# A recurrent stage in fp32 products in place of products of fp16 halves

## The edit

The recurrent weights stay in fp32, in a tile of their own. Each gate slot of a half takes two products, of the fp32 weights with the fp32 rows of h where VectorE wrote them, in place of eight, of two weight parts with two parts of h over two blocks of 128. The scaling and splitting of the weights, the fp16 parts of h and the scales in ScalarE's and VectorE's operations go. Cut to its core:

```diff
         HOT = TILES * 128
         work = sb("work", [128, GATH + HOT + HOT + HOT // 2])
         wihT = sb("wihT", [128, 2, 4 * D])
-        w16 = sb("w16", [128, 2, 2, 4 * D], F16)
+        whhT = sb("whhT", [128, 2, 4 * D])
         ident = sb("ident", [128, 128])
         ones = sb("ones", [128, 128])
         smallT = sb("smallT", [128, 24])
         biasT = sb("biasT", [128, 8])
-        wtop = sb("wtop", [128, 1])
-        expo_f = sb("expo_f", [128, 1])
-        expo_i = sb("expo_i", [128, 1], I32)
-        up_i = sb("up_i", [128, 1], I32)
-        down_i = sb("down_i", [128, 1], I32)
-        seed_i = sb("seed_i", [128, 1], I32)
         units_i = sb("units_i", [1, 3, SLOTS], I32)
         groups_i = sb("groups_i", [1, 1], I32)
 
         xproj = arena[:, 0:8 * N].rearrange("p (s k c) -> p s k c", s=8, k=KS)
         stage_w = [arena[:, i * 8 * D:(i + 1) * 8 * D].rearrange("p (m d) -> p m d", m=8) for i in range(2)]
-        whhT = arena[:, 16 * D:24 * D].rearrange("p (a g) -> p a g", a=2)
-        wmag = arena[:, 24 * D:32 * D]
 
         gath = [work[:, t * TILES * ROW:(t + 1) * TILES * ROW].rearrange("p (i r) -> p i r", i=TILES) for t in range(3)]
         onehot = work[:, GATH:GATH + HOT].rearrange("p (i n) -> p i n", i=TILES)
...
-                w_flat = whhT.rearrange("p a g -> p (a g)")
-                dve.wait_ge(wt_copied, 8)
-                dve.scalar_tensor_tensor(out=wmag, in0=w_flat, scalar=-1.0, in1=w_flat, op0=ALU.mult, op1=ALU.max).then_inc(wmag_ready, 1)
-                dve.wait_ge(wmag_ready, 1)
-                dve.tensor_reduce(wrow[:, :], wmag, AX.X, ALU.max).then_inc(wrow_ready, 1)
-                dve.wait_ge(wrow_psum, 1)
-                dve.tensor_reduce(wtop1[:, :], wrow_p, AX.X, ALU.max).then_inc(wtop1_ready, 1)
-                dve.wait_ge(wtop_psum, 1)
-                chain = stepper(wscale_step, 7, 0)
-                chain(dve.tensor_scalar(wtop[:, :], wtop_p, 2.0 ** -60, None, ALU.max))
-                chain(dve.tensor_copy(expo_f[:, :], wtop[:, :].bitcast(I32)))
-                chain(dve.tensor_scalar(expo_i[:, :], expo_f[:, :], 2.0 ** -23, None, ALU.mult))
-                chain(dve.tensor_copy(expo_f[:, :], expo_i[:, :]))
-                chain(dve.tensor_scalar(up_i[:, :], expo_f[:, :], -2.0 ** 23, 267 * 2.0 ** 23, ALU.mult, ALU.add))
-                chain(dve.tensor_scalar(seed_i[:, :], expo_f[:, :], -2.0 ** 23, 282 * 2.0 ** 23, ALU.mult, ALU.add))
-                chain(dve.tensor_scalar(down_i[:, :], expo_f[:, :], 2.0 ** 23, -28 * 2.0 ** 23, ALU.mult, ALU.add))
-                up = up_i[:, :].bitcast(F32)
-                for a in range(2):
-                    dve.tensor_scalar(w16[:, 0, a, :], whhT[:, a, :], up, None, ALU.mult).then_inc(w16_ready, 1)
-                for a in range(2):
-                    dve.wait_ge(w16_ready, a + 1)
-                    dve.scalar_tensor_tensor(out=w16[:, 1, a, :], in0=whhT[:, a, :], scalar=up, in1=w16[:, 0, a, :],
-                                             op0=ALU.mult, op1=ALU.subtract).then_inc(w16_ready, 1)
                 logits(0, 0)
                 run_maxima(0, 0)
                 split_maxima(0, 0)
...
-            RESTART = 11
-
-            def phases(eng, step, seeds, reset, check, ahead=None, redo=None):
+            RESTART = 7
...
-                    if seeds is None:
+                    if seeds is None and groups > 1:
...
-                run(WARM, KS, 5, lambda s: s + 1, 0, 0, None)
+                run(WARM, KS, 5, lambda s: s if reads else s + 1, 0, 0, None)
...
-                    pe.matmul(bank[q][:, 0:378], w16[:, 0, 0, 0:128], w16[:, 0, 0, 0:378], start=True, stop=True
+                    pe.matmul(bank[q][:, 0:378], whhT[:, 0, 0:128], whhT[:, 0, 0:378], start=True, stop=True
                               ).then_inc(banks_open, 1)
-                    pe.matmul(bank[2 + q][:, 0:126], w16[:, 0, 0, 0:128], w16[:, 0, 0, 0:126], start=True, stop=True
+                    pe.matmul(bank[2 + q][:, 0:126], whhT[:, 0, 0:128], whhT[:, 0, 0:126], start=True, stop=True
                               ).then_inc(banks_open, 1)
 
-                def products(q, dest, slots, part, ca, cb, final):
+                def products(q, dest, slots, rows, ca, cb):
                     for s in slots:
                         m = SLOT_GATE[s]
-                        for wpart in range(2):
-                            for kk in range(2):
-                                last = pe.matmul(dest[:, s - slots[0], ca:cb], w16[:, wpart, kk, 128 * m:128 * m + 128],
-                                                 h16[q][:, part, kk, ca:cb], start=False,
-                                                 stop=final and s == slots[-1] and wpart == 1 and kk == 1,
-                                                 skip_group_check=True)
+                        for kk in range(2):
+                            last = pe.matmul(dest[:, s - slots[0], ca:cb], whhT[:, kk, 128 * m:128 * m + 128], rows[:, kk, :],
+                                             start=False, stop=s == slots[-1] and kk == 1, skip_group_check=True)
                     return last
 
-                def step(n, row_out, k, lo, then):
+                def step(n, row_in, k, lo, then):
                     for q in range(2):
                         a, b, ca, cb = span(q, lo)
+                        rows = hrow(row_in, a, b)
                         pe.wait_ge(ifg_seeded[q], n + 1)
                         pe.sem_inc(waited4, 1)
-                        pe.wait_ge(h1_ready[q], n + 1)
+                        if isinstance(n, int) and n == 0:
+                            pe.wait_ge(zeroed, 4)
+                        else:
+                            pe.wait_ge(h32_ready[q], n)
                         pe.sem_inc(waited4, 1)
-                        products(q, ifg_p[q], range(2, 8), 0, ca, cb, False)
-                        pe.wait_ge(h2_ready[q], n + 1)
-                        pe.sem_inc(waited4, 1)
-                        products(q, ifg_p[q], range(2, 8), 1, ca, cb, True).then_inc(ifg_psum[q], 1)
+                        products(q, ifg_p[q], range(2, 8), rows, ca, cb).then_inc(ifg_psum[q], 1)
                         pe.wait_ge(o_seeded[q], n + 1)
                         pe.sem_inc(waited4, 1)
-                        products(q, o_p[q], range(2), 0, ca, cb, False)
-                        products(q, o_p[q], range(2), 1, ca, cb, True).then_inc(o_psum[q], 1)
+                        products(q, o_p[q], range(2), rows, ca, cb).then_inc(o_psum[q], 1)
...
-                down = down_i[:, :].bitcast(F32)
-                up = seed_i[:, :].bitcast(F32)
-
                 def seed_ifg(q, k, lo):
                     a, b, ca, cb = span(q, lo)
                     act.activation(ifg_p[q][:, :, ca:cb],
                                    xproj[:, 2:8, bass.ds(k, 1), a - lo:b - lo].rearrange("p s k c -> p s (k c)"),
-                                   ACT.Copy, scale=up).then_inc(ifg_seeded[q], 1)
+                                   ACT.Copy).then_inc(ifg_seeded[q], 1)
...
-                        act.activation(g[:, 2:6, :], ifg_p[q][:, 0:4, ca:cb], ACT.Sigmoid, scale=down).then_inc(act_done[q], 1)
-                        act.activation(g[:, 6:8, :], ifg_p[q][:, 4:6, ca:cb], ACT.Tanh, scale=down).then_inc(act_done[q], 1)
+                        act.activation(g[:, 2:6, :], ifg_p[q][:, 0:4, ca:cb], ACT.Sigmoid).then_inc(act_done[q], 1)
+                        act.activation(g[:, 6:8, :], ifg_p[q][:, 4:6, ca:cb], ACT.Tanh).then_inc(act_done[q], 1)
                         act.wait_ge(o_psum[q], n + 1)
-                        act.activation(g[:, 0:2, :], o_p[q][:, :, ca:cb], ACT.Sigmoid, scale=down).then_inc(th_ready[q], 1)
+                        act.activation(g[:, 0:2, :], o_p[q][:, :, ca:cb], ACT.Sigmoid).then_inc(th_ready[q], 1)
...
-                    dve.tensor_scalar(o_p[q][:, :, ca:cb],
-                                      xproj[:, 0:2, bass.ds(k, 1), a - lo:b - lo].rearrange("p s k c -> p s (k c)"),
-                                      up, None, ALU.mult).then_inc(o_seeded[q], 1)
+                    dve.tensor_copy(o_p[q][:, :, ca:cb],
+                                    xproj[:, 0:2, bass.ds(k, 1), a - lo:b - lo].rearrange("p s k c -> p s (k c)")).then_inc(o_seeded[q], 1)
...
-                    dve.scalar_tensor_tensor(out=h16[q][:, 0, :, ca:cb], in0=o, scalar=H_UP, in1=t,
-                                             op0=ALU.mult, op1=ALU.mult).then_inc(h1_ready[q], 1)
                     dve.tensor_tensor(hrow(row_out, a, b), o, t, ALU.mult).then_inc(h32_ready[q], 1)
-
-                def make_h2(q, n, row_out, lo):
-
-                    a, b, ca, cb = span(q, lo)
-
-                    dve.wait_ge(h32_ready[q], n + 1)
-                    dve.scalar_tensor_tensor(out=h16[q][:, 1, :, ca:cb], in0=hrow(row_out, a, b), scalar=H_UP,
```

(39 more changed lines are left out.)

## The program it belongs to

```python
def _lstm(x, W_ih, W_hh, b_ih, b_hh):
    x_proj = jnp.einsum('btd,gd->btg', x, W_ih) + b_ih + b_hh
    h0 = jnp.zeros((x.shape[0], W_hh.shape[1]), x.dtype)
    c0 = jnp.zeros_like(h0)

    def step(carry, xp):
        h, c = carry
        gates = xp + h @ W_hh.T
        i, f, g, o = jnp.split(gates, 4, axis=-1)
        c = jax.nn.sigmoid(f) * c + jax.nn.sigmoid(i) * jnp.tanh(g)
        h = jax.nn.sigmoid(o) * jnp.tanh(c)
        return ((h, c), h)
    ...
lstm_out = _lstm(x, W_ih, W_hh, b_ih, b_hh)
logits = jnp.einsum('bth,lh->btl', lstm_out, W_lin) + b_lin
g = (argmax of logits, 0 or 1)[..., None]
w = g * lstm_out
inc = jnp.cumsum(w, axis=1)
result = 2.0 * lstm_out + (inc - w) * fw_att + (inc[:, -1:, :] - inc) * bw_att
```

## Baseline

| | |
|---|---|
| device time, median of 3 runs | 948.52 us (944.19 to 949.37) |
| the profiled execution | 953.26 us, of which the profile's span is 951.4 us |
| mean granted TensorE clock in it | 0.897 of full |
| instructions | 31682 |

### Profiler output for the unedited kernel

One profiled execution on the slowest core, in us unless ns is written; L12 is line 12 of the kernel. 1 busy time (PEld: TensorE's weight loads), 2 busy tenths in 40 slices (PEclk: granted clock), 3 DMA queues, 4 the chain that ended last, 5 costly groups with the idle time before them and its releaser, 6 DMA issues. The chain is left out here.

```text
span 951.4 us, 31682 instructions
## 1 busy us (share of the span) xinstructions
PE 726.1 (76%) x10801; PEld 632.3 (66%) x10801; DVE 718.8 (76%) x2235; ACT 541.3 (57%) x1498; POOL 408.0 (43%) x442
## 2 busy tenths in 40 slices
PE   3662158877667878678887678865799999999976
PEld 2442146666556667556666566755789999999956
DVE  5661577888768888688897887862578888888877
ACT  2342234446446445465444655535578888888892
POOL 2006777777777777777777777300000000000000
PEclk9785578989889998798898987999799999999989
DMA  9546455655655555555565555313300000000004
GB/s 241 164 136 138 106 138 142 148 149 142 148 135 149 147 150 143 138 143 150 144 148 147 145 150 146 96 51 91 58 4 2 0 0 1 3 0 0 0 3 135
DMA packets 78356, 98.30 MB, mean 103 GB/s; under 512 B 23138, under 2 KB 64929, under 8 KB 78241
## 3 DMA queue, kind: packets, MB, share of 16 engines
q0 software_dynamic: 19968, 56.26, 23.7%
q1 hardware_dynamic: 53718, 36.51, 14.9%
q10 hardware_dynamic: 4556, 4.30, 1.6%
HBM read 79.53 MB, written 17.49 MB: 102 GB/s over the span
## 5 line engine op out<-in xcount | busy, mean ns | idle before, releaser
L515 POOL DMA_INDIRECT work<-node_table,src_p x416 | 400.2, 962 | 198.5 <-issue 125.5
L771 PE MATMUL bank<-work 128*128 128x260 f32 x832 | 239.4, 443 | 20.7 <-DVE work L1021 17.6
L1511 PE MATMUL bank<-h,w 128*128 128x62 f16 (+2 forms) x7296 | 231.4, 193 | 14.8 <-issue 12.7
L1511 PEld LDWEIGHTS bank<-h,w 128*128 128x128 f16 x7296 | 227.8, 98 | 18.6 <-issue 16.5
L771 PEld LDWEIGHTS bank<-work 128*128 128x128 f32 x832 | 175.3, 219 | 59.9 <-DVE work L1021 27.9
L1495 POOL MEMSET arena<- 128x2 f32 x1 | 0.1, 102 | 255.6 <-DVE arena L1794 255.6
L795 PE MATMUL bank<-yT,wihT 128*128 128x125 f32 x832 | 106.2, 282 | 4.1 <-ACT yT L628 4.1
L623 ACT ACTIVATE work<-work,prob_a 128x65 f32<-128x65 f32 x416 | 102.5, 370 | 1.4 <-issue 1.4
L795 PEld LDWEIGHTS bank<-yT,wihT 128*128 128x128 f32 x832 | 98.3, 194 | 5.6 <-issue 4.7
L1021 DVE TENSOR_TENSOR work<-work,bank 128x1040 f32<-128x1040 f32 x78 | 97.7, 1254 | 1.4 <-ACT bank L614 1.4
L610 ACT ACTIVATE shrink<-dm 128x4 f32<-128x4 f32 x26 | 5.3, 205 | 147.9 <-DVE acc L1028 131.3
(11 more groups left out here) (238 smaller groups left out, 1056.8 us busy)
## 6 DMA issues: line engine op xcount, KB each, us to landing
work<-node_table,src_p POOLq DMA_INDIRECT x416
done_acc<-node_acc SPq DMA_DIRECT2D x27, 127.0 KB
acc<-node_acc SPq DMA_DIRECT2D x26, 130.0 KB
node_acc<-acc SPq DMA_DIRECT2D x26, 130.0 KB
xf<-in_x SPq DMA_DIRECT2D x27, 125.0 KB
x_new<-xf SPq DMA_DIRECT2D x27, 125.0 KB
node_table<-arena SPq DMA_DIRECT2D x5, 577.5 KB
node_acc<-arena SPq DMA_DIRECT2D x5, 568.8 KB
```

The source lines that it names most:

```text
L515: pool.indirect_dma_start(out=gath[t][:, i, :], out_offset=None, in_=table, in_offset=bass.IndirectOffsetOnAxis(src_p[t][:, i:i + 1], 0)). ...
L771: last = pe.matmul(agg_p, onehot[:, i, :], gath[m % 3][:, i, 0:MSG], start=(i == 0), stop=(i == TILES - 1))
L1511: last = pe.matmul(dest[:, s - slots[0], ca:cb], w16[:, wpart, kk, 128 * m:128 * m + 128], h16[q][:, part, kk, ca:cb], start=False, stop=f ...
```

## On the chip

Change in run time: +18.0%.

| | before | after |
|---|---|---|
| median of the runs | 948.94 us (944.19 to 953.51) | 1121.67 us (1116.62 to 1124.43, one more at 1488.21) |
| profiled execution, and its span | 953.26 us, 951.4 us | 1116.62 us, 1114.7 us |
| instructions | 31682 | 24135 |
| mean granted TensorE clock, profiled execution | 0.897 | 0.916 |

The ratio is 1.1803, 95% interval 1.1714 to 1.1892. It leaves out the execution of 1488.21 us, which ran at a mean granted clock of 0.673 and without which the median after is 1118.91 us.

What follows compares the result with a forecast made beforehand. The prediction took TensorE to bound the recurrent stage, with each fp32 pair limited by its weight load. It summed 948.5 + 174 - 8 = 1114 us, with a range of 1080 to 1152 us.

Steps and rivals of the forecast that it cites:

- TensorE bounds the steps before and after: Recurrent stage: 128 fp16 products a step at 31.7 ns, 4.06 us, 231 us over 57 steps; other engines' work fits beside them.
- What a pair costs: Recurrent steps after the change: one fp32 load and matmul with 62 columns takes 107 to 119 ns, 111 ns likely.
- two 128-column fp32 loads for a product of a single column: Startup: 0.50 us at about half clock, read as 0.21 us a load, about 105 ns at full clock, nearly the whole pair.
- The rival: Recurrent steps: loads hide behind 62 columns, pair 62 ns, step 4.0 us, kernel about 937 us; faster by over 0.5%: chance 0.13.
- The other source: Projection: 32 pairs of 125 columns in 3.81 us, less about 0.2 us for the end, about 114 ns a pair.
- 174 us more in the steps: Recurrent steps: 64 pairs at 111 ns make 7.1 us a step, 3.05 us more, 174 us over 57 steps.
- 8 us less from the setup: Before the graph stage: dropping the weights' scaling, some 10 us of VectorE work where TensorE waited 5.57 and 5.49 us, gains 8 us.
- The sum, +166 us: Whole kernel: 174 us more in the steps less 8 us of setup, from 948.5 to 1114 us.
- the one-column product: Startup: product of one column behind two 128-column loads, 0.50 us at about half clock, used to price the fp32 load.

## Afterwards

### Why the prediction was right

The main cause of the outcome is the fp32 weight load. Each recurrent product loads 128 columns of fp32 weights and then passes only 61 to 63 columns of h. The trace has an fp32 product as two records of load and matmul, so that a step has 64 pairs in place of 128 of fp16, and a pair takes 111.7 ns in place of 31.7 ns: 7.15 us a step against 4.06 us, and 176 us more over 57 steps. With 96 weight columns in place of 128 and the same h, a pair took 85.1 ns and the kernel 1025 us; with 64 weight columns, 58.0 ns and 938 us. With 31 columns of h behind 128 weight columns a pair still took about 110 ns at full clock. The Trainium skill, page "TensorE: Matmul & The Clock Gate", section "LDWEIGHTS (loading the stationary operand)", gives a load as the number of its columns over 1.2, in ns, which makes an estimate of 107, 80 and 53 ns for the three widths. The time of a pair agrees, 5 ns above each, where TensorE has its full clock; at a granted clock of 0.50 a pair with 128 weight columns measured 213 ns. The same page, section "Weight-path perf modes — Fast Weight Load (FWL) and DoubleRow", has a fast load for 128 columns of weights that aren't FP32; the fp16 pair of 31.7 ns with 128 columns fits, being far below 107 ns.

Point by point:

- TensorE bounds the steps before and after: right. Before, it had work in 231.3 of 245.3 us; after, in 407.4 of 407.5 us, with the h of a half ready 2.3 us before TensorE comes back to it.
- What a pair costs was the open term. The prediction took the load to be the limit, from two 128-column fp32 loads for a product of a single column (0.50 us at half clock), and the pair to be 111 ns; it measured 111.7 ns. The rival, that 62 columns would pass in 62 ns and the loads hide behind them, fell with the narrower weights. Its condition was wrong, and its price somewhat high: with 64 weight columns load and columns together took 58.0 ns. The other source, the projection's pairs of 125 columns, was put at 114 ns; 3.81 us less 0.2 us over 32 pairs is 113 ns, and after the first of them they start 112 ns apart. They could not tell load from columns: in the graph stage 16 fp32 pairs of 260 columns took 3.77 us, 226 ns or 0.87 ns a column without the end of the last (0.38 us), and at that rate 125 columns cost an estimated 109 ns, as much as the load.
- 174 us more in the steps: the busy time grew by 176.1 us, but the stage by 162.2 us. The prediction counted the kernel before as if its 57 steps took the 231 us of their work. They took 245.3 us: TensorE stood still for 5.07 and 4.91 us, while its first pass through new instructions met the transfer of x, and for 4 us in short gaps. With that transfer put off the kernel before took 0.9885 of its time and the two waits were gone. The fp32 kernel has almost no idle time there (407.4 of 407.5 us), so these 14 us came back to it. Fewer instructions alone don't explain that: with 64 of the 128 weight columns the instructions are the same, their pace is double, and waits of 1.98 and 1.87 us were back. The lower clock after each long wait of the kernel before is no part of the 14 us, as it lengthens the 231 us from which the prediction counted.
- 8 us less from the setup: this step failed. "VectorE works some 10 us on it before unit 0's messages can free the first gather buffers; I count 8 us gained." Unit 0 was indeed turned 6.25 us sooner, but VectorE then waited for unit 1's gathered rows, 11.84 us in place of 6.39 us, and went on at 118.47 us against 118.99 us. With the setup put back it went on at 117.50 us, and the kernel took 1116.4 us, against 1121.67 us without. The steps began at 659.1 us against 657.8 us before, but this start scatters by up to 8 us between runs of the same code. Within what the runs resolve, the gain is zero.
- The sum, +166 us, came so near by luck, because the two missed terms, 8 us that weren't gained and 14 us that were, nearly cancel; by either alone it would still have been inside the range of 1080 to 1152 us. The medians differ by 172.7 us and the profiled executions by 163.4 us, both inside the interval of the ratio (163 to 180 us).

### What to carry to other kernels

An fp32 product whose weights change every time cost the longer of its load and its columns' passing here: a pair with 128 weight columns took 110 to 112 ns with 31 and 62 columns behind the load, and about 226 ns with 260 in the graph stage. With 62 columns to pass, splitting into fp16 parts, four products for one, is 1.8 times faster on TensorE (128 x 31.7 against 64 x 111.7 ns). Look for a load with almost nothing behind it in the same trace, as the one-column product was, to price it before a change. Work that is removed ahead of a gather is worth the gather's slack: look at who waits for whom one unit later, not at the unit where the work was.

### What the runs showed of the hardware that was not expected

- The granted clock fell to the level of 1.2 GHz while TensorE was busy all the time. With 31 columns of h behind each 128-column fp32 load it was 1.00 in the first 2.6 us of the steps, 0.65 in the next 5 us and about 0.50 from then to their end, over 1100 us. With 61 to 63 columns behind the same loads it was 1.00 over all the 407 us of the profiled execution. That need not hold each time: one of the changed kernel's four executions took 1488.21 us, and 3648 pairs at 213 in place of 111.7 ns would add 370 us to the 1118.91 us of the others, which is an estimate, as no trace of that execution exists. A row of nines for TensorE doesn't tell that it runs at full clock.
- A transfer that nothing waits for can stop an engine. The read-back of x, at 182 to 261 GB/s over its first 14 us, was needed only in the last stage, but with new instructions due at the same time TensorE waited two times about 5 us; the profile names the idle time "issue". In each of the waits the trace has one 16 KB packet of the DMA queue "instruction", and TensorE goes on 1.4 to 1.5 us after it has landed; that queue is TensorE's, as its packets fell from 36 to 22 when TensorE's loops alone were shortened. With the transfer put off there were no waits above 1 us, neither in the new code nor later, when the transfer ran at 159 GB/s beside code that was not new. With less new code one of the two waits stayed. The clock was low after each wait: 0.64 over the 5.7 us between the two and 0.85 over the 13.3 us behind the second.
